# One block for projections, heads and output projection in three attention layers

## The edit

`attention` replaces `project`, `heads` and `out_proj`. It takes a list of projections (`items`); `lead` of them come ahead of the first step, the others are put into the steps by `during`. The later ones share bank 7. On TensorE and VectorE the values of step i-4 come ahead of the transposes of step i-3. Tiles 0 and 1 of the output projection come in the last steps. Layer 1's query heads are put in another order, so that the two heads of a step use two different key heads, and the keys are projected once. GpSimd's wait for the fetched rows goes. Removed code is left out here where it stands above.

```diff
-    def by_head(a, order, twice=False):
+    paired = [8 * (c // 4) + 4 * e + c % 4 for c in range(NCH) for e in range(2)]
+    def by_head(a, order, heads=None):
         h = a.reshape(-1, HD, a.shape[1])[:, order]
-        if twice:
-            h = np.repeat(h, 2, axis=0)
+        if heads is not None:
+            h = h[heads]
         return h.reshape(-1, a.shape[1]).T
+    def rows_of_pairs(a):
+        return a.reshape(NH, HD, a.shape[1])[paired].reshape(NH * HD, a.shape[1])
     L["l1a"] = []
-    for nm, tw in (("q", False), ("k", True)):
+    for nm, which in (("q", paired), ("k", None)):
         for tag, order in (("", fwd), ("s", bwd)):
-            L["l1a"].append((f"w{nm}{tag}", by_head(w[f"L1_attn_W{nm}"], order, tw)))
+            L["l1a"].append((f"w{nm}{tag}", by_head(w[f"L1_attn_W{nm}"], order, which)))
     L["l1a"].append(("wv", w["L1_attn_Wv"].T))
-    L["l1a"].append(("wo", chunked(w["L1_attn_Wo"].T)))
+    L["l1a"].append(("wo", chunked(rows_of_pairs(w["L1_attn_Wo"].T))))
     L["lora"] = []
-    for nm, tw in (("q", False), ("k", True)):
+    for nm, which in (("q", paired), ("k", None)):
         L["lora"].append((f"{nm}A", w[f"L1_attn_{nm}A"]))
         for tag, order in (("", fwd), ("s", bwd)):
-            L["lora"].append((f"{nm}B{tag}", by_head(w[f"L1_attn_{nm}B"], order, tw)))
...
+        def attention(tag, keys_of, v_col, causal, wo, row_scale=None, bias=None, items=(), lead=0, during=(), rope=None,
+                      q_by=None, k_by=None, v_by=None, first_wait=None):
@@ -442,10 +419,38 @@
             recip_done, scaled, trans_done = bsem(f"{tag}_recip"), bsem(f"{tag}_scaled"), bsem(f"{tag}_trans")
             act_copy, dve_copy, pv_done = bsem(f"{tag}_act_copy"), bsem(f"{tag}_dve_copy"), bsem(f"{tag}_pv")
             out_done, dve_step = bsem(f"{tag}_out"), bsem(f"{tag}_dve")
+            item_made, taken_act, taken_dve, added = (bsem(f"{tag}_item"), bsem(f"{tag}_taken_act"), bsem(f"{tag}_taken_dve"),
+                                                      bsem(f"{tag}_added"))
+            made, biased = bsem(f"{tag}_made"), bsem(f"{tag}_biased")
+            wo3 = v3(wo, NCH)
             keys = [P, S] if causal else [S, S]
             blocks = [(kc, qc) for kc in range(SC) for qc in range(SC) if kc * P < keys[qc]]
...
             n_bl = len(blocks)
+            issue = list(range(lead))
+            step_items = []
+            for n in during:
+                step_items.append(list(range(len(issue), len(issue) + n)))
+                issue += step_items[-1]
+            step_items += [[] for _ in range(n_it + 5 - len(step_items))]
+            early = lead + sum(during[:3])
+            item_bank = [4 + n % 4 if n < early else 7 for n in issue]
+            prior = [max([m for m in range(n) if item_bank[m] == item_bank[n]], default=None) for n in issue]
+            last_in = {bk: max([n for n in issue if item_bank[n] == bk], default=None) for bk in (4, 5, 6, 7)}
+            def on_act(n):
+                return items[n][1] == "act"
+            def taken_by(eng, n):
+                mine = sum(on_act(m) == on_act(n) for m in range(n + 1))
+                eng.wait_ge(taken_act if on_act(n) else taken_dve, mine)
+            def ready(eng, n):
+                if rope is None or items[n][1] == "act":
+                    taken_by(eng, n)
+                else:
+                    eng.wait_ge(added, sum(items[m][1] == "second" for m in range(n + 1)))
             def at(e, m):
                 return (e * n_bl + m) * HD
...
@@ -463,8 +468,18 @@
             with nc.Block(no_gpsimd_drain=True) as block:
                 @block.tensor
                 def _(pe):
+                    def project(n):
+                        if prior[n] is not None:
+                            taken_by(pe, prior[n])
+                        for l, r, col, wide in items[n][0]:
+                            last = nc.tensor.matmul(bank[item_bank[n]][:, col:col + wide], l, r, start=True, stop=True)
+                        last.then_inc(item_made, 1)
                     def scores(i):
                         b, c = divmod(i, NCH)
+                        if items and b == 0:
+                            ready(pe, k_by(c))
+                            ready(pe, q_by(c))
                         if i >= 2:
                             pe.wait_ge(exp_done, 4 * (i - 1))
                         for qc in range(SC):
@@ -480,12 +495,15 @@
                         if i >= 1:
                             pe.wait_ge(act_copy, i)
                             pe.wait_ge(dve_copy, i)
+                        elif items:
+                            taken_by(pe, last_in[4])
+                            taken_by(pe, last_in[5])
                         for e in range(2):
                             for m, (kc, qc) in enumerate(blocks):
                                 for r in range(2):
                                     tr = nc.tensor.transpose(bank[4 + r][:, at(e, m):at(e, m) + HD],
                                                              prob[half(r), i % 4, e, qc, kc * P:(kc + 1) * P], ident[half(r), half(r)])
...
+                                    if e == 1 and m == n_bl - 1:
                                         tr.then_inc(trans_done, 1)
                     def values(i):
@@ -494,6 +512,11 @@
                         pe.wait_ge(dve_copy, i + 1)
                         if i >= 1:
                             pe.wait_ge(out_done, i)
+                        elif items:
+                            taken_by(pe, last_in[6])
+                        if items:
+                            for n in v_by(i):
+                                ready(pe, n)
                         for kc in range(SC):
                             q0 = P if causal and kc == 1 else 0
                             for e in range(2):
@@ -504,16 +527,55 @@
                                 if kc == SC - 1:
                                     mm.then_inc(pv_done, 1)
+                    def out(t):
+                        pe.wait_ge(out_done, NCH * (t // SC + 1))
+                        if t == 0 and items:
+                            taken_by(pe, last_in[7])
+                        if t >= 1:
+                            pe.wait_ge(exp_done, 4 * n_it)
+                        for c in range(NCH):
+                            last = nc.tensor.matmul(bank[(7, 0, 1, 2)[t]][:, 0:P], bigA[:, c, t * P:(t + 1) * P], wo3[:, c, :],
+                                                    start=c == 0, stop=c == NCH - 1)
+                        last.then_inc(made, 1)
+                    if first_wait is not None:
+                        first_wait(pe)
+                    for n in range(lead):
+                        project(n)
                     for i in range(n_it + 4):
+                        todo = step_items[i]
+                        if rope is not None and todo:
+                            project(todo[0])
                         if i < n_it:
                             scores(i)
+                        if rope is None and todo:
+                            project(todo[0])
+                        if 0 <= i - 4 < n_it:
+                            values(i - 4)
                         if 0 <= i - 3 < n_it:
                             transposes(i - 3)
...
+                        for n in todo[1:]:
+                            project(n)
+                        if i >= n_it + 1 and i - n_it - 1 < SC:
+                            out(i - n_it - 1)
+                    for t in range(SC, NT):
+                        out(t)
                 @block.vector
                 def _(dve):
+                    def take_item(n):
+                        what, dst, factor = items[n][1:4]
+                        dve.wait_ge(item_made, n + 1)
+                        src = bank[item_bank[n]][:, :]
+                        if what == "dve":
+                            dve.tensor_scalar(dst, src, factor, None, ALU.mult).then_inc(taken_dve, 1)
+                        else:
+                            job = sum(items[m][1] == "second" for m in range(n))
+                            if job >= 4:
+                                dve.wait_ge(added, job - 3)
+                            dve.scalar_tensor_tensor(out=rope[0 if what == "first" else 1][job % 4], in0=src, scalar=factor,
+                                                     in1=items[n][4], op0=ALU.mult, op1=ALU.mult).then_inc(taken_dve, 1)
                     def row_max(i):
                         b, c = divmod(i, NCH)
                         dve.wait_ge(scores_done, 2 * i + 2)
@@ -554,19 +616,47 @@
                             dve.wait_ge(pv_done, 2 * (i - 1))
                         dve.tensor_copy(half_of(i, 1), turned(1)).then_inc(dve_copy, 1)
+                    def add_out(t):
+                        dve.wait_ge(made, t + 1)
+                        dve.tensor_tensor(r_tok[:, t, :], bank[(7, 0, 1, 2)[t]][:, 0:P], base[:, t, :], ALU.add)
```

(159 more changed lines are left out.)

17 lines of the change are left out of this document (2 added, 15 removed).

## What the kernel has to compute

```python
# layer 0: causal, a bias by distance
q, k, v = x @ qkv                       # 16 heads each
o = softmax(causal(q @ k.T / 8 + bias)) @ v
x = layernorm(x + o @ out_w)
# layer 1: 16 query heads, 4 key-value heads, low-rank additions, rotary
def lora(x, W, A, B): return x @ W.T + x @ A.T @ B.T * 2
q, k = rope(lora(x, Wq, qA, qB)), rope(lora(x, Wk, kA, kB))
k, v = repeat(k, 4), repeat(lora(x, Wv, vA, vB), 4)
x = layernorm(x + lora(softmax(q @ k.T / 8) @ v, Wo, oA, oB))
# layer 3: queries and keys of unit length, a scale for each head, bias on the output
q, k = unit(x @ w_q), unit(x @ w_k)
x = layernorm(x + softmax(q @ k.T * exp(scale)) @ (x @ w_v) @ w_out + b_out)
```

## Where the time went without the edit

| | |
|---|---|
| time before, median of 3 | 4694.4 us (4693.51 to 4694.5) |
| the profiled execution's own time | 4703.74 us |
| its span | 4701.8 us |
| busy, share of the span: PE, PEld, DVE, ACT, POOL | 70, 46, 57, 40, 22% |
| mean granted clock of TensorE, 1.0 being 2.4 GHz | 0.828 |
| scores of layer 0 / 1 / 3 lie between about | 108 and 840 / 1024 and 2250 / 3450 and 4650 us |
| PE idle in one group: layer 0, 204 to 216 and 240 to 256 us | 8.0 of 28 us |
| PE idle in one group: layer 1, 1200 to 1260 us | 11.3 of 60 us |
| PE idle in one group: layer 3, 3954 to 4014 us | 9.5 of 60 us |

### Profiler output for the unedited kernel

The page is one execution under the profiler, slowest core; times in us unless marked ns, Lnnn a source line. Parts: engine busy times, 40 slices in busy tenths (PEclk is TensorE's granted clock), DMA queues, the critical chain, the costliest instruction groups (busy, mean ns, idle before and its releaser), DMA issues. The chain is left out here.

```text
span 4701.8 us, 68228 instructions
## 1 busy us (share of the span) xinstructions
PE 3282.2 (70%) x22190; PEld 2149.5 (46%) x22190; DVE 2698.6 (57%) x8554; ACT 1862.3 (40%) x5208; POOL 1020.1 (22%) x1244
## 2 busy tenths in 40 slices
PE   5776877566776776777576767667676676668666
PEld 3554455334544544544443444434444454445444
DVE  3655555135554564555456655556566677666766
ACT  1543455123331431433333323233354556455645
POOL 0433244031431342243100000000020222022202
PEclk9888888778887887888777878788787898888878
DMA  2000000210000000000000000000000000000000
GB/s 87 3 2 4 2 2 2 96 46 4 1 3 3 1 3 3 1 3 3 35 1 0 0 0 0 0 0 0 0 1 3 3 0 3 3 3 0 3 3 2
DMA packets 21294, 38.66 MB, mean 8 GB/s; under 512 B 2172, under 2 KB 16541, under 8 KB 19928
## 3 DMA queue, kind: packets, MB, share of 16 engines
q1 hardware_dynamic: 18792, 32.09, 2.0%
q0 software_dynamic: 2304, 4.37, 0.4%
HBM read 28.13 MB, written 8.68 MB: 8 GB/s over the span
## 5 line engine op out<-in xcount | busy, mean ns | idle before, releaser
L579 POOL TENSOR_TENSOR prob<-prob,rsum 128x512 f32<-128x512 f32 x512 | 522.2, 1041 | 835.0 <-DVE rsum L544 835.0
L472 PE MATMUL banks<-bigB,bigA 64*128 64x256 f32 (+1 forms) x3072 | 434.5, 407 | 109.5 <-ACT prob L596 79.3
L531 DVE TENSOR_REDUCE nmax<-banks 128x4 f32<-128x1024 f32 x256 | 312.6, 1224 | 178.1 <-PE banks L472 177.5
L500 PE MATMUL banks<-probT,bigC 128*64 128x256 f32 (+1 forms) x3072 | 396.8, 380 | 15.0 <-DVE bigA L549 15.0
L472 PEld LDWEIGHTS banks<-bigB,bigA 64*128 64x128 f32 x3072 | 266.9, 200 | 240.2 <-ACT prob L596 141.7
L486 PE MATMUL banks<-w_const,prob 64*128 64x64 f32 x5632 | 266.2, 234 | 98.7 <-ACT probT L609 50.1
L486 PEld LDWEIGHTS banks<-w_const,prob 64*128 64x128 f32 x5632 | 230.8, 146 | 216.5 <-POOL prob L579 145.5
L596 ACT ACTIVATE prob<-banks,nmax,tiny 128x256 f32<-128x256 f32 x512 | 284.4, 567 | 79.4 <-DVE nmax L538 78.7
L596 ACT ACTIVATE prob<-banks,nmax 128x256 f32<-128x256 f32 x512 | 238.6, 480 | 85.5 <-DVE nmax L531 83.0
L555 DVE COPY probT<-banks 128x512 f32<-128x512 f32 (+1 forms) x384 | 239.7, 624 | 16.1 <-PE banks L486 16.1
L500 PEld LDWEIGHTS banks<-probT,bigC 128*64 128x64 f32 x3072 | 192.7, 138 | 104.7 <-ACT probT L609 22.5
(11 more groups left out here) (369 smaller groups left out, 7046.3 us busy)
## 6 DMA issues: line engine op xcount, KB each, us to landing
home_l<-in_l1f SPq DMA_DIRECT2D x1, 2321.5 KB, 13.2
bigA<-in_l0f SPq DMA_DIRECT2D x4, 578.0 KB, 3.8
bigB<-in_l0f SPq DMA_DIRECT2D x4, 578.0 KB, 5.8
home_l<-in_l2f SPq DMA_DIRECT2D x1, 2312.0 KB, 9.9
home_l<-in_l1a SPq DMA_DIRECT2D x1, 2176.0 KB, 8.2
home_l0a<-in_l3a SPq DMA_DIRECT2D x1, 2120.0 KB, 9.6
home_l0a<-in_l0a SPq DMA_DIRECT2D x1, 2048.0 KB, 10.3
slots<-prob SPq DMA_DIRECT2D x2, 1024.0 KB, 6.8
```

The source lines that it names most:

```text
L472: mm = nc.tensor.matmul(bank[2 * (i % 2) + e][:, qc * S:qc * S + keys[qc]], bigA[half(e), c, b * S + qc * P:b * S + qc * P + P], keys_of(c ...
L500: mm = nc.tensor.matmul(bank[6][half(e), q0:S], bigC[:, b * SC + kc, v_col(2 * c + e):v_col(2 * c + e) + HD], probT[:, i % 2, e, kc * S:kc ...
L531: reduced = dve.tensor_reduce(nmax[:, i, :, :], banks[:, 2 * (i % 2):2 * (i % 2) + 2, :] .rearrange("p e (q t) -> p e q t", q=SC), op=ALU. ...
L579: pool.tensor_tensor(v, v, rsum[:, i, e, :].unsqueeze(2).broadcast_to([P, SC, S]), ALU.mult)\
```

## Timing with the edit

Run time went down by 1.0%.

The changed kernel takes 4647.55 us (median of 4 runs, 4633.8 to 4661.36) against 4694.45 us before: a ratio of 0.990, 95% interval 0.9873 to 0.9927. It is 47 us faster, where 163 us were forecast. The profiled execution has a span of 4658.4 us against 4701.8 us, 43.4 us less.

The account below looks back on a forecast made before the run. TensorE was taken to set the time where the change acts; 6 + 10.4 + 4 = 20.4 us a group (layers 0, 1, 3), 8 groups, 163 us: 4694 becomes 4531. Predicted 4530 us, 8 times in 10 between 4455 and 4610.

Parts of the forecast that it names:

- idle time at the seams: Layer 0, behind the projections and ahead of the output projection: 6 of 8 us idle TensorE a group counted as won.
- The same step in layer 1: Layer 1's attention: 7 of about 11 us idle TensorE a group goes, values ahead of the transposes included.
- the only bank of the later projections: Bank 7, where TensorE waits for VectorE's multiply: named as a cost, left inside the counts without its own size.
- Dropping keys: Layer 1's projections: two key chunks in place of four drop 8 instructions at 0.43 us, 3.4 us a group.
- Values ahead of the transposes: Layer 1's loop: removes the transposes' wait for GpSimd, 2.0 us in nine iterations, 0.22 us in each.
- The drain: Last steps of an attention, filled with two output projection tiles; in layer 3 order and drain together win 4 us.
- The way to end slower: Layers 0 and 1: projections in the loop stall the chain, 30 us a group, about 4770 us; chance of slower 0.05.

## Review

### Why the prediction was wrong, and where

**The main cause.** In layer 0 the change took 3.1 us of idle time off TensorE in a group and gave it 3.2 us more work; in layer 1 it put new waits in the place of the old idle time (11.3 us before, 10.8 us after). The projections were to fill the seams around the heads, but in the heads TensorE had no room for them: in layer 0 a step of the heads without projections takes 2.13 us (0.81 scores, 0.52 transposes, 0.80 values, back to back), with two projections in it 4.29 us. Two projections on their own take 1.72 us. So there they were added in full, with 0.44 us on top. The kernel with both layers' projections put back into blocks of their own took 4633.4 us, against 4647.6 us for the changed kernel, and layer by layer, which is the safer comparison: layer 0 72.9 against 72.8 us a group, layer 1 83.9 against 85.1. The overlap as made is worth nothing. The 47 us that were gained come mostly from layer 1, whose key heads are projected once in place of twice: 27 us of its eight groups, at 3.4 us each.

**The step that failed: idle time at the seams was taken for time that the change gives back.** The prediction counted 8 us of idle TensorE at layer 0's seams, took 6 of them as won, and 7 us in layer 1 besides the dropped keys. The 8 us were too many from the start: the stretch in which they were counted ends 0.9 us behind the attention (255.1 us), and an attention of layer 0 has 6.7 us of idle time on average. It fell to 3.6 us a group (0.8 us ahead of the first scores, 2.0 us behind the last ones), in layer 1 only from 11.3 to 10.8. In layer 0 the 3.1 us were all paid back in work, 62.4 to 65.6 us at the full clock, a cost that the prediction did not have. The projections stand there in thirteen rows among the heads, ten of them of a single one, and each row pays 0.2 us once (1.06 us for the first in place of 0.86), which makes 2.6 of the 3.2 us; the other 0.6 us is not broken down. With six a step in the first three steps, which leaves seven rows, work fell by 1.4 us and a group by 1.2 us, and this count says 1.2. "Changing tiling mode (not just tile) drains the TensorE", the Trainium skill says in TensorEngine Tiling (Array Packing), Key Properties. By that rule the lone product's extra 0.2 us is the drain; the trace agrees: six in a row between two sets of scores took 5.35 us, the extra 0.2 us once and not six times, and 12 transposes took 0.52 us from start to start with a projection behind them and 0.43 us with scores, which use the array in the same mode.

**The same step in layer 1: old idle time turned into a new wait.** In the first steps TensorE waited 2.6 us a group for queries that GpSimd had still to add and 2.7 us for a bank that VectorE had still to read. The prediction did not have the first wait, and it left the second, for the only bank of the later projections, inside its counts without a price. Most of both went with a longer lead: with one more query projected ahead of the first scores in layer 1 (and so four products in place of six for the last bank alone), and eight projections in place of two in layer 0, the two waits fell to 1.1 us, layer 1 from 85.1 to 79.9 us and layer 0 from 72.8 to 69.6 us a group, and the kernel took 4571.8 us, 2.5% under the kernel before (the two layers' gains make 67 us of the 76 us between it and the changed kernel). Against projections in blocks of their own that overlap is worth 3.3 us a group in layer 0 and 4.0 us in layer 1. So part of the forecast gain was there to be had, but only with a longer lead.

**Dropping keys: right.** Eight instructions at 0.43 us, 3.4 us a group. Layer 1 without overlap gained 4.5 us a group, and its work at the full clock fell by 3.8 us (73.0 to 69.2), 3.4 of them these.

**Values ahead of the transposes: right in the loop, wrong in the sum.** The forecast was 0.22 us a step. With transposes first again in the changed kernel, a pair of steps in layer 1 took 5.86 in place of 5.67 us, so a step wins 0.10 us. But the values then wait for ScalarE's copy of the transposes (4.1 us in a group, 1.35 of them behind the last scores), the time from the last scores to the end is 0.6 us longer, and the whole attention was 85.0 us in one order and 85.1 in the other. In layer 0 values first costs time: with transposes first a group had 2.4 us of idle time in place of 3.6 and took 71.0 us in place of 72.8, part of that by the clock.

**The drain: over-sized.** Layer 3 was to win 4 us by order and drain and won 1.2. The merged output projection alone won 0.8 us there. The drain had little room: before the change its steps in layer 3 took 1.7 to 1.9 us, and transposes and values alone fill 1.66 us of that (0.64 and 1.02).

**The clock: not in the sum.** In layer 0 of the changed kernel the granted clock is at its lower level (1.2 GHz) for the first 8 to 9 us of most groups; before, it was there for under 4 us in half of the groups and for 11 to 12 us in the others, with a second stretch among the heads. The mean did not move (7.6 and 7.9 us). In layer 1 it fell from 8.8 to 5.0 us, worth 1.7 us, which the overlap lost again by work and waits. With a lead of eight projections layer 0's was 4.4 us. The short lead of two ends in a 0.78 us stop of TensorE, but that this stop keeps the clock low is not shown: with transposes first and the same stop the lower clock lasted about 3 us in four of eight groups.

**The way to end slower** (every projection stalls the chain of scores, maximum and exponential in full) did not come: in layer 0's steps with projections no wait of TensorE is longer than 0.2 us. Its price of 30 us a group also counted all 24 and 22 projections, of which 2 and 4 come ahead of the heads and not in the loop.

### What to carry to other kernels

Before you count idle time at a seam as won, ask whether the engine that is idle there is full in the stretch that the work moves into: sum its instructions from start to start over one step, and if they fill the step, what you move costs there what it cost before, and the most that is left to win is the seam's own idle time. A large product put alone among small tiled ones costs more than in a row, so move them in rows. Do not start the first consumer as early as it can start, but give it a lead: here six more projections ahead of the first scores in layer 0 and one more query in layer 1 were worth 3.2 and 5.2 us a group, 67 us in all, more than the change itself.

### What the runs showed that was not expected

Layer 2, which the change does not touch, does not take the same time in every kernel. Between the last product of layer 1's attentions and the first scores of layer 3, in the view by window, the changed kernel and then the one with a longer lead:

```profile
2231.90:3445.30 1213.40, 865.16 (x4210) 512.71 (x4210) 705.51 (x2175) 399.31 (x794) 43.18 (x32) 0.78 0.01 3
```

```profile
2168.50:3355.60 1187.10, 838.98 (x4208) 503.91 (x4208) 703.97 (x2174) 399.21 (x794) 43.16 (x32) 0.80 0.01 4
```

The same instructions took 1213 or 1187 us, a difference of 26 us, over half of what the change brought; TensorE's busy time differs by the same 26 us. The changed kernel's four runs lie in two pairs 27 us apart (4634 and 4661 us). That layer 2 makes the difference there too is likely but not shown, as only a run of 4660.4 us, with the longer stretch, has a trace. Before the change the stretch took 1206 us. What picks one or the other is open; since it is over half the size of the effect, kernels here are best compared layer by layer.
